# Second-layer scatters issued with at most two in flight

**Profiler page.** One profiled execution on the slowest core, in us unless ns is written; L12 is line 12 of the kernel. 1 busy time (PEld: TensorE's weight loads), 2 busy tenths in 40 slices (PEclk: granted clock), 3 DMA queues, 4 the chain that ended last, 5 costly groups with the idle time before them and its releaser, 6 DMA issues. The chain is left out here.

```text
span 1362.2 us, 19842 instructions
## 1 busy us (share of the span) xinstructions
PE 1105.7 (81%) x5536; PEld 830.2 (61%) x5538; DVE 783.0 (57%) x1925; ACT 522.7 (38%) x1419; POOL 511.5 (38%) x487
## 2 busy tenths in 40 slices
PE   6669999999959997788899999778249979999200
PEld 5446667777748986555567778744126758888100
DVE  4967786665025554899986773474115735555233
ACT  2337665555114444355555553311013324444100
POOL 0667775564000000666565560238650000000475
PEclk9879999999969998899999999889559989999655
DMA  9432222221475554222222210245537215555343
GB/s 361 172 97 86 93 94 74 78 71 43 176 183 179 179 180 134 89 78 74 78 71 72 76 53 6 73 174 210 182 130 215 80 59 163 163 163 160 100 126 113
DMA packets 116214, 167.21 MB, mean 123 GB/s; under 512 B 15136, under 2 KB 88736, under 8 KB 113952
## 3 DMA queue, kind: packets, MB, share of 16 engines
q1 hardware_dynamic: 76464, 107.46, 25.0%
q0 software_dynamic: 12288, 33.57, 7.7%
q10 hardware_dynamic: 27360, 24.92, 5.3%
HBM read 103.11 MB, written 62.78 MB: 122 GB/s over the span
## 5 line engine op out<-in xcount | busy, mean ns | idle before, releaser
L1211 PE MATMUL bank<-big_a,probsT 128*128 x760 | 200.2, 359 | 0.0
L856 POOL TENSOR_TENSOR parts<-wq,parts 128x256 fp32r<-128x256 f32 x64 | 49.1, 767 | 380.8 <-ACT parts L1101 380.8
L1110 ACT ACTIVATE probs<-bank,negmax 128x256 f32<-128x256 f32 (+3 forms) x256 | 135.0, 537 | 122.4 <-DVE negmax L1025 114.0
L917 PE MATMUL bank<-kT,qT 128*128 128x256 f32 (+3 forms) x512 | 171.9, 458 | 0.0
L1697 POOL DMA_INDIRECT big_a<-ys_dram,slot_r x64 | 62.1, 970 | 281.1 <-PEq L1680 261.9
L933 PE MATMUL bank<-const,probs 128*128 128x128 f32 x640 | 129.6, 276 | 27.6 <-DVE probs L1037 27.5
L949 PE MATMUL bank<-probsT,big_b 128*128 128x512 f32 (+3 forms) x512 | 149.1, 434 | 0.0
L1211 PEld LDWEIGHTS bank<-big_a,probsT 128*128 128x128 f32 x760 | 131.4, 194 | 20.7 <-issue 1.7
L1289 DVE TENSOR_TENSOR work<-work,bank 128x96 f32<-128x96 f32 (+1 forms) x190 | 51.5, 271 | 159.4 <-ACT work L1256 159.4
L1025 DVE TENSOR_REDUCE negmax<-bank 128x1 f32<-128x256 f32 (+3 forms) x256 | 113.6, 486 | 47.2 <-PE bank L919 46.0
L901 PE MATMUL bank<-parts 128*128 128x512 f32 x256 | 116.9, 492 | 19.8 <-POOL parts L856 15.2
(11 more groups left out here) (208 smaller groups left out, 2011.7 us busy)
## 6 DMA issues: line engine op xcount, KB each, us to landing
probs<-xs_dram SPq DMA_DIRECT2D x190, 128.0 KB
ys_dram<-work ACTq DMA_DIRECT2D x190, 128.0 KB
work<-khT_dram SPq DMA_DIRECT2D x64, 256.0 KB
xs_dram<-big_a SPq DMA_DIRECT2D x12, 1024.0 KB, 20.2
wq<-in_wq SPq DMA_DIRECT2D x64, 128.0 KB
big_a<-in_gu SPq DMA_DIRECT2D x1, 6144.0 KB, 18.5
stack_dram<-parts SPq DMA_DIRECT2D x24, 256.0 KB
xlow<-stack_dram SPq DMA_DIRECT2D x48, 128.0 KB
```

The source lines that it names most:

```text
L917: nc.tensor.matmul(s.ps[bank][:, at:at + w], s.qT[:, par, i * P:(i + 1) * P], s.kT[:, par, 0:w], start=True, stop=False)
L1110: nc.scalar.activation(s.probs[:, par, ROW_AT[i]:ROW_AT[i] + (i + 1) * P], s.ps[bank][:, at:at + (i + 1) * P], ACT.Exp, bias=s.negmax[:, p ...
L1211: mm = nc.tensor.matmul(s.ps[2 + i % 2][:, 0:W], rowsT[:, i % 2, k * P:(k + 1) * P], gu[:, k, bass.ds(e * W, W)], start=k == 0, stop=k == ...
```

**Old kernel.**

| what | value |
|---|---|
| median of 3 runs | 1363.74 us (1362.78 to 1365.15) |
| the profiled execution's own time | 1363.39 us |
| its span in the profile | 1362.2 us |
| busy: PE, DVE, ACT, POOL | 81%, 57%, 38%, 38% |
| DMA traffic | 167.21 MB, mean 123 GB/s |
| queue of GpSimd's DMAs (q0) | 33.57 MB, 7.7% of 16 engines' span |
| queue of SyncE's loads and stores (q1) | 107.46 MB, 25.0% of 16 engines' span |

**Task.**

```python
xn = _layernorm(x)
x = x + attn1(xn) + ffn1(xn)

def attn1(x):                     # 16 query heads of width 16 on 4 key and value heads, causal
    q, k = rope(x @ Wq + bq), rope(x @ Wk + bk)
    scores = einsum('bhgnd,bhsd->bhns', group(q), k) / sqrt(d)   # summed over the 4 query heads of a group
    att = softmax(where(mask, scores, -inf))
    return (att @ (x @ Wv + bv)) @ Wo + bo

def ffn1(x):                      # routed and shared experts
    h = rmsnorm(x) * norm_w
    topk_w, topk_ids = top_k(softmax(h @ gate_w.T), 4)
    buf = zeros((E, C, 256)).at[sorted_eid, pos].set(h[tok], mode='drop')   # the scatter
    g, u = split(einsum('ech,ehf->ecf', buf, w13), 2)
    eo = einsum('eci,eih->ech', silu(g) * u, w2)
    routed = zeros_like(h).at[tok].add(eo[sorted_eid, pos] * weight)
    return x + routed + silu(h @ sg) * (h @ su) @ sd
```

**Modification.** In the attention stage of the second layer, GpSimd issues the four scatters of a tile one by one, and from the third scatter of the stage on waits ahead of each until the last but one has landed. The order of the scatters, their data, and all other engines' programs stay the same. `scatter_tile` already takes the choices as an argument.

```diff
             for t in range(EARLY_TILES, TILES):
-                scatter_tile(nc, s, d, 1, t, moved)
+                for k in range(TOPK):
+                    before = t - EARLY_TILES + (k >= 2)
+                    if before:
+                        pool.wait_ge(moved[(k + 2) % TOPK], 16 * before)
+                    scatter_tile(nc, s, d, 1, t, moved, (k,))
             for k in range(TOPK):
                 pool.wait_ge(moved[k], 16 * (TILES - EARLY_TILES))
```

**Forecast.** It took a backlog from the unbroken scatter stream to hold up the second layer's attention. From 1363.7 us, 30 us gained less about 7 us taken back, 23 us net, gave 1341 us, between 1329 and 1375 us.

**After the run.** Run time went down by 2.6%.

The kernel became faster: 1327.65 us (1326.15 to 1328.8) against 1364.16 us before, a ratio of 0.9735 with a 95% interval of 0.972 to 0.9751.

What follows compares the result with a forecast made beforehand.

Steps and rivals of the forecast that it cites:

- The delay comes from an unbroken stream, not from a scatter as such: Second layer's attention: a backlog from 40 scatters issued without a pause, 1.28 us each, starts ScalarE's first exponential 12.8 us late.
- one prompt start of ScalarE: Routing stage, scatters in bursts of eight at the same pace: ScalarE starts 1.23 us after its release, without the delay.
- a backlog: Second layer's attention: what an unbroken stream of scatters was said to build up, delaying ScalarE; breaking the stream may remove it.
- Two units at half clock cost 14 us in place of 44.2 us, 30 us gained: TensorE, shift matmuls of attention units 0 to 2: without the backlog some 14 us for 44.2 us, 30 us gained.
- The loads and the scatters share the DMA engines with faster units, take back 7 us: Second layer's attention: loads and longer scatters share the DMA engines with faster units, about 7 us taken back.
- The scatters take 74 us, which costs nothing: GpSimd, second layer's attention: forty scatters at 1.85 us each end near 1034 us, long before the attention, so cost nothing.
- The strongest other way, every scatter in flight delays the signals, throttled or not, 1388 us: Second layer's attention: TensorE's signals stay delayed until 1034 us in place of 1010 us, 24 us more; no separate chance given.

**Why the prediction was right in its mechanism and off in its size.**

**The main cause.** Before, GpSimd issued 40 scatters of 128 rows in one stream, one each 1.28 us. From 12 to 16 us into such a stream on, ScalarE, VectorE and SyncE saw TensorE's signals late, by up to nearly 38 us, until a few microseconds after the last scatter. Two attention units took 44.2 us; with the change they take 11.1 us. These 33.1 us are nearly all of the 35.3 us between the two spans. What the change brings is the pause between scatters, not the bound on those in flight. With a pause of GpSimd's own (a 0.55 us fill after each scatter, no bound) the kernel took 1329.12 us. With a bound of eight that never binds, and so no pause, it took 1362.51 us. The kernel with the change takes 1327.65 us, the one before 1364.16 us.

**The delay comes from an unbroken stream, not from a scatter as such: right.** The prediction read this from the routing stage, where bursts of eight did no harm. The sign that it took, one prompt start of ScalarE, was weaker than it looked. GpSimd's timeline of before has the first scatter of that burst:

```profile
916.84 1.03 POOL L761 DMA_INDIRECT xs_dram<-xn,slot_w  x1 [8.03 <-DVE slot_r L744]
```

The exponential in question started at 922.98 us, 6.1 us into the burst, and in the attention stage an unbroken stream did no harm either in its first 12 us. So the inference was right with some luck, and the runs are what shows it: bursts of eight with a wait after each, in the attention stage, took 1331.1 us. It also called the cause a backlog. If this means scatters in flight, it was not so: with all scatters put after the last load of weights each landed within 3.0 us, at most three of them in flight, and ScalarE still waited 36.71 us at one stroke.

**Two units at half clock cost 14 us in place of 44.2 us, 30 us gained: nearly.** They cost 11.1 us, 3 us less than taken. The granted clock was 0.50 in 977 to 983 us and 0.94 in the next 6 us, so the half clock did not last through both.

**The loads and the scatters share the DMA engines with faster units, take back 7 us: this is the term that failed.** It was put at 7 us and measured nothing. The 13 units from 2 to 15 took 68.7 us where they had taken 71.0 us. TensorE was busy for 6.00 of 6 us in each stretch from 977 to 1001 us, with the DMA engines at 0.76 to 0.95. The next units' queries and keys were loaded early enough, so full DMA engines held up no engine but GpSimd. The 2.3 us less fit the clock: at the start of these units the granted clock was 0.61 before (1019 to 1025 us) and 0.94 after (983 to 989 us). The term was put in for competition that the rows had not shown; without it, and with 33.1 for 30 us, the sum is 1331 us, and the 2.3 us from the later units bring it near the measured time.

**The scatters take 74 us, which costs nothing: the price was right, the length was not.** They took 1052.60 - 960.23 = 92.4 us, 2.4 us each, because landings took longer while the loads ran: GpSimd then stood idle for up to 5.52 us ahead of a scatter, and for 0.7 us or less ahead of the four from 1042.36 us on, when the DMA engines were nearly free. The attention's last VectorE instruction ended at 1072.4 us, so some 17 us of room were left between the last landing and the end of the stage.

**The strongest other way, every scatter in flight delays the signals, throttled or not, 1388 us: refuted.** With two in flight from 960 to 1052 us ScalarE's first exponential came 0.8 us after its matmuls began.

**What stays open** is which part of the chip the stream and TensorE's signals share. A quarter of the bytes in each row left the delay (1361.27 us), so it lies with the row transfers or completions that a scatter makes, or with GpSimd's making of them; these were not tried apart. The profile models the ends of matmuls, so a late signal and a matmul that really ends late look alike. The Trainium skill, Perfetto Trace Analysis, section "Summary: the profiler window per engine type", says that TensorE's end is an estimate, and that the way of its signal is hidden. This case agrees, as the wait showed only in the engines that waited for TensorE's matmuls (in the kernel before, ScalarE's first exponential came 12.8 us after they were done). That TensorE began its next matmuls on time when they needed ScalarE alone (0.05 us after an exponential ended) speaks for the signals.

**What to carry to other kernels.**

Do not issue a long row of indirect DMAs from GpSimd back to back beside engines that wait for TensorE: here one each 1.6 to 1.7 us in place of one each 1.28 us was enough, and a pause of 4.5 us after eight nearly was. The sign in a profile is ScalarE and VectorE waiting long for TensorE, with "remote" or an old load as releaser, while the DMA engines are mostly idle. If a limit on the number in flight helps, test whether it is the limit or the pause that it makes: a limit that never binds bought nothing here, and a pause alone bought nearly everything.

**What the runs showed of the hardware.**

- An unbroken stream of GpSimd's indirect DMAs (128 rows each, one in 1.28 us) delays what ScalarE, VectorE and SyncE wait for from TensorE. The waits end in the order of TensorE's signals, in the kernel before 2.8 to 8.4 us apart for the six that were followed. The delay begins after about 12 us: with the stream started at 1034.36 us, the first late start of ScalarE came at 1046.25 us. It ends a few microseconds after the stream: last issue at 1085.05 us, ScalarE free at 1091.38 us.
- A scatter each 1.67 us does not do it, at DMA shares up to 1.02. 40 scatters at 1.59 us on average, in runs of a few, hardly do: one wait of 0.80 us was seen.
- The size of the rows did not matter: rows of 256 bytes at 27 GB/s did the same as rows of 1 KB at 89 GB/s.
- A scatter of 128 KB lands 2.4 us after its issue with the DMA engines free. The Trainium skill, DMA: Bandwidth & Descriptors, section "Anatomy of one DMA — SWDGE (gpsimd) path", gives a fixed 2.0 us plus bytes at 436 GB/s, an estimate of 2.3 us for 128 KB; the trace agrees. GpSimd, waiting for the last but one, then issues only 3.18 us after that one's issue, so its wait adds 0.8 us to the landing.
